# Attention on one core: each score matmul paired with a maximum matmul, values in three blocks per two steps, the maximum's PSUM as a ring of four banks

**Profile.** How to read it: one execution, slowest core, us unless ns; L and a number is a source line. 1 busy time by engine, 2 the same in 40 slices (tenths; PEclk the granted TensorE clock), 3 DMA queues, 4 the chain that set the end, 5 groups by cost and what they waited for, 6 DMA issues and landing times. The chain is left out here.

```text
span 6625.4 us, 158271 instructions
## 1 busy us (share of the span) xinstructions
PE 6478.3 (98%) x57104; PEld 3104.0 (47%) x57104; DVE 5736.9 (87%) x6163; ACT 4965.3 (75%) x9045; POOL 512.6 (8%) x535
## 2 busy tenths in 40 slices
PE   7999999979999999999999999999999999999997
PEld 6888888843333333333333333333333333333335
DVE  4555555479999999999999999999999999999992
ACT  3333333318888888888888888888888888888886
POOL 2222222210000000000000000000000000000000
PEclk9999999969999999999999999999999999999999
DMA  2111111111111111111111111111111111111113
GB/s 94 46 45 45 45 45 46 39 28 22 32 32 33 33 34 33 31 29 30 29 30 29 30 29 30 30 29 30 29 30 29 30 33 33 33 33 34 35 50 122
DMA packets 252068, 248.24 MB, mean 37 GB/s; under 512 B 168040, under 2 KB 212840, under 8 KB 244968
## 3 DMA queue, kind: packets, MB, share of 16 engines
q1 hardware_dynamic: 240288, 207.07, 14.1%
q0 software_dynamic: 11024, 30.94, 2.0%
HBM read 159.26 MB, written 76.58 MB: 36 GB/s over the span
## 5 line engine op out<-in xcount | busy, mean ns | idle before, releaser
L963 DVE TENSOR_REDUCE mx<-sc 128x1 f32<-128x1024 f32 x4096 | 5000.4, 1223 | 78.8 <-PE sc L842 46.1
L944 ACT ACTIVATE pr<-st 128x512 f32<-128x512 f32 x8120 | 4410.8, 596 | 610.2 <-PE st L856 341.5
L865 PE MATMUL pv<-pr,vst 128*32 128x256 f32 x32768 | 2617.5, 392 | 24.0 <-ACT oT L933 16.2
L856 PE MATMUL st<-experts 50*128 50x512 f32 x8120 | 2038.5, 498 | 4.6 <-ACT pr L944 3.0
L842 PE MATMUL sc<-experts 48*128 48x512 f32 x8192 | 1655.3, 401 | 36.5 <-DVE mx L963 27.7
L856 PEld LDWEIGHTS st<-experts 50*128 50x128 f32 x8120 | 758.6, 183 | 1681.2 <-ACT pr L944 1674.3
L865 PEld LDWEIGHTS pv<-pr,vst 128*32 128x32 f32 x32768 | 648.9, 108 | 1522.6 <-ACT pr L944 770.0
L842 PEld LDWEIGHTS sc<-experts 48*128 48x128 f32 x8192 | 790.4, 190 | 77.0 <-DVE mx L963 66.2
L433 ACT ACTIVATE gated<-gate 128x512 f32<-128x512 f32 x256 | 152.0, 598 | 632.9 <-PE up L76 632.7
L603 DVE TENSOR_TENSOR hraw<-gated,up 128x512 f32<-128x512 f32 x256 | 173.2, 686 | 433.8 <-ACT gated L433 430.7
L76 PE MATMUL gate<-xT,experts 128*128 128x512 f32 x1536 | 406.7, 401 | 11.6 <-issue 11.6
(11 more groups left out here) (106 smaller groups left out, 1308.2 us busy)
## 6 DMA issues: line engine op xcount, KB each, us to landing
experts<-parts_d SPq DMA_DIRECT2D x372, 256.0 KB, 4.2
parts_d<-part SPq DMA_DIRECT2D x64, 512.0 KB, 3.0
x_in<-in_L_attn_hidden_states SPq DMA_DIRECT2D x16, 512.0 KB, 4.5
v_d<-v_sb SPq DMA_DIRECT2D x32, 256.0 KB, 2.2
vst<-v_d SPq DMA_DIRECT2D x128, 64.0 KB, 2.2
experts<-turned SPq DMA_DIRECT2D x512, 4.0 KB
sums_d<-oT SPq DMA_DIRECT2D x256, 32.0 KB
whole<-sums_d POOLq DMA_DIRECT2D x32, 256.0 KB, 3.0
```

Of the source, the lines that this page charges most:

```text
L856: nc.tensor.matmul(score_bank(at, x + grp), kr[par][r0:r0 + ROWSM, kb * P:(kb + 1) * P], qr[par][r0:r0 + ROWSM, q0:q0 + GT], start=True, s ...
L865: last = nc.tensor.matmul(pv[VC * j:VC * (j + 1), cols], vst[par][:, kb, :], pr[:, (QSUB * kb + j) % PRING, cols], start=(kb == 0 and half ...
L944: nc.scalar.activation(pr[:, (QSUB * kb + j) % PRING, :], score_bank(2 * at + q, x), ACT.Exp).then_inc(st_read, 1)
L963: nc.vector.reduce_max(mx[par][:, u // MAXU, u % MAXU:u % MAXU + 1], sc[g % 2][:, :], AX.X).then_inc(sc_read, 1)
```

**Timings so far.**

- median of 3 runs: 6622.78 us
- the three runs: 6648.15, 6622.78, 6618.87 us
- span of the profiled execution: 6625.4 us
- busy: PE, DVE, ACT, POOL: 6478.3 (98%), 5736.9 (87%), 4965.3 (75%), 512.6 us (8%)
- maxima on DVE, 128x1024: 4096, 5000.4 us busy
- exponentials on ACT, 128x512: 8120, 4410.8 us busy

**Task.**

```python
xn = layernorm(x)                            # x is (2, 4096, 256)
q, k, v = heads of (xn @ Wq.T + bq), (xn @ Wk.T + bk), (xn @ Wv.T + bv)   # 16 heads of 16
scores = einsum('bqhd,bkhd->bhqk', q * SCALE, k)
probs  = softmax(scores, axis=-1)            # with the row's maximum taken off
attn   = einsum('bhqk,bkhd->bqhd', probs, v) @ Wo.T + bo
out = x + attn + mixture_of_experts(xn)      # 8 experts, all computed, weighted by a router
```

**Change tried.**

- PE takes the maxima bank by bank (`max_bank`), in row group 1, and each score in row group 0 (the first maxima, before any score, alternate between the groups). The two are issued one after the other as a pair, and each waits for its own bank. The number of matmuls stays.
- Two `kb` make a round of 8 such pairs. Values are issued for the `kb` two before: 512 columns at once after the third pair, 256 after the sixth and 256 after the eighth.
- `sc` is a ring of four banks. DVE reduces banks 0 and 1 together, then 2, then 3: 6 reductions for a tile of queries in place of 4.
- The extra rows are written for one row group only (except for the last super), so SP issues 4 DMAs in place of 8 for a super.
- PE, ACT and DVE wait on constants and no more on values held relative to a register (`in_turn` in place of `counted`).

The core of the diff:

```diff
-MAXW = 1024
-MAXU = S // MAXW
-UNITS = QT * MAXU
-AHEAD = 16
+BANKS = S // GT
+RINGB = 4
+MAXIMA = 3 * BANKS // RINGB
+AHEAD = 4
...
-        sc = [pb(f"sc{i}", [P, MAXW], F32) for i in range(2)]
+        sc = pb("sc", [P, RINGB * GT], F32)
...
+        def reductions(g):
+            return 3 * (g // RINGB) + (1, 1, 2, 3)[g % RINGB]
...
-            def max_unit(g, u, par, hf):
-                t, k = divmod(u, MAXU)
-                q0 = hf * QH + t * P
-                pe.wait_ge(sc_read, g - 1 + SC_PRE)
-                for grp in range(2):
-                    r0, k0 = 64 * grp, k * MAXW + grp * GT
-                    last = nc.tensor.matmul(sc[g % 2][:, grp * GT:(grp + 1) * GT], qr[par][r0:r0 + TERMS, q0:q0 + P],
-                                            kr[par][r0:r0 + TERMS, k0:k0 + GT], start=True, stop=True)
-                last.then_inc(sc_full, 1)
+            def max_bank(g, t, b, par, hf, grp):
+                r0, q0 = 64 * grp, hf * QH + t * P
+                if g >= RINGB:
+                    pe.wait_ge(sc_read, reductions(g - RINGB))
+                nc.tensor.matmul(sc_bank(g % RINGB), qr[par][r0:r0 + TERMS, q0:q0 + P],
+                                 kr[par][r0:r0 + TERMS, b * GT:(b + 1) * GT], start=True, stop=True).then_inc(sc_full, 1)
...
-            def score_pair(s, kb, j0, par, hf, at):
-                x, final = QSUB * kb + j0, at == SUPERS - 1
-                if not final or x < STB:
-                    pe.wait_ge(st_read, s * SLOTS + x + 2 - STB + READ_PRE)
+            def score(s, x, par, hf, at, grp):
+                final = at == SUPERS - 1
+                if not final or x < STB:
+                    pe.wait_ge(st_read, s * SLOTS + x + 1 - STB + READ_PRE)
...
-                        for half in range(2):
-                            score_pair(s, kb, 2 * half, par, hf, here)
-                            u = 2 * kb + AHEAD + half
-                            to = q + 1 + u // UNITS
-                            if not (last and to >= 2 * heads):
-                                max_unit(UNITS * (s + 1) + u, u % UNITS, to // 2 % RING, to % 2)
-                            if kb == 0:
-                                if not (first and q == 0):
-                                    times_v(s - 1, KB - 1, par if hf else 1 - par, half)
-                                if half and hf == 0:
-                                    pe.wait_ge(v_loaded, (n + 1) * V_LOADS * DMA)
-                            else:
-                                if kb == 1 and half == 0:
-                                    pe.wait_ge(sums_ready, s + 1)
-                                times_v(s, kb - 1, par, half)
+                        for i in range(BANKS):
+                            score(s, BANKS * r + i, par, hf, here, 0)
+                            if not (last and to >= 2 * heads):
+                                max_bank(((s + 1) * QT + t) * BANKS + i, t % QT, i, to // 2 % RING, to % 2, 1)
+                            if i == 2:
+                                values(2 * r, 0, GT)
+                            if i == 5:
+                                values(2 * r + 1, 0, GT // 2)
+                            if i == 7:
+                                values(2 * r + 1, GT // 2, GT)
...
-            def max_unit(g, u, par):
-                dve.wait_ge(sc_full, g + 1)
-                nc.vector.reduce_max(mx[par][:, u // MAXU, u % MAXU:u % MAXU + 1], sc[g % 2][:, :], AX.X).then_inc(sc_read, 1)
+            def maximum(g, t, i, par):
+                c, col = divmod(i, 3)
+                first, n = ((0, 2), (2, 1), (3, 1))[col]
+                dve.wait_ge(sc_full, g + RINGB * c + first + n)
+                nc.vector.reduce_max(mx[par][:, t, i:i + 1], sc_bank(first, n), AX.X).then_inc(sc_read, 1)
```

More of the change, by code:

```diff
@@ L625, in attention_phase @@
         oT = sb("oT", [P, GT], F32)
-        mx = [sb(f"mx{i}", [P, QT, MAXU], F32) for i in range(2)]
+        mx = [sb(f"mx{i}", [P, QT, MAXIMA], F32) for i in range(2)]
         nm = sb("nm", [P, QT], F32)
@@ L717, in first_order @@
         def first_order(g):
[L719 to L722, removed]
+            if g >= QT * BANKS:
+                return divmod(g % (QT * BANKS), BANKS)
+            half, rest = divmod(g, QT * RINGB)
+            return rest // RINGB, half * RINGB + rest % RINGB
         @block.sync
@@ L736, in load_v, with rows @@
                              ).then_inc(v_loaded, DMA)
-            def rows(par, hf):
-                for grp in range(2):
+            def rows(par, hf, groups):
+                for grp in range(groups):
                     r = 64 * grp + TERMS
@@ L762, in _ @@
             wait_alone(sp, max_chain, LINKS_M, passed)
-            rows(0, 0)
+            rows(0, 0, 1)
             def early(piece):
@@ new lines, in score @@
+            def score(s, x, par, hf, at, grp):
+                final = at == SUPERS - 1
+                if not final or x < STB:
+                    pe.wait_ge(st_read, s * SLOTS + x + 1 - STB + READ_PRE)
+                if final and x == STB:
+                    pe.wait_ge(sc_read, reductions(SUPERS * QT * BANKS - 1))
+                if final and x >= WIDE:
+                    pe.wait_ge(st_read, s * SLOTS + x + 1 - WIDE + READ_PRE)
+                kb, j = divmod(x, QSUB)
+                r0, q0 = 64 * grp, hf * QH + j * GT
+                nc.tensor.matmul(score_bank(at, x), kr[par][r0:r0 + ROWSM, kb * P:(kb + 1) * P],
+                                 qr[par][r0:r0 + ROWSM, q0:q0 + GT], start=True, stop=True).then_inc(st_full, 1)
@@ L863, in times_v @@
+            def times_v(s, kb, par, c0, c1):
+                if c0 == 0:
                     pe.wait_ge(st_read, s * SLOTS + QSUB * (kb + 1) + READ_PRE)
                 for j in range(QSUB):
-                    last = nc.tensor.matmul(pv[VC * j:VC * (j + 1), cols], vst[par][:, kb, :], pr[:, (QSUB * kb + j) % PRING, cols],
-                                            start=(kb == 0 and half == 0), stop=(kb == KB - 1), skip_group_check=True)
-                if half:
+                    last = nc.tensor.matmul(pv[VC * j:VC * (j + 1), c0:c1], vst[par][:, kb, :], pr[:, (QSUB * kb + j) % PRING, c0:c1],
+                                            start=(kb == 0 and c0 == 0), stop=(kb == KB - 1), skip_group_check=True)
+                if c1 == GT:
@@ L912, in _, with values @@
-            counted(pe, body)
-            for half in range(2):
-                times_v(SUPERS - 1, KB - 1, RING - 1, half)
+                    def values(kb, c0, c1):
+                        if kb >= 2:
+                            if kb == 2 and c0 == 0:
+                                if hf == 0:
+                                    pe.wait_ge(v_loaded, (n + 1) * V_LOADS * DMA)
+                                if here:
+                                    pe.wait_ge(sums_ready, s + 1)
+                            times_v(s, kb - 2, par, c0, c1)
+                        elif here:
+                            times_v(s - 1, KB + kb - 2, par if hf else 1 - par, c0, c1)
@@ new lines, in body @@
+                    pe.wait_ge(rows_in, (s + 1 + (here == SUPERS - 1)) * ROW_MOVES * DMA)
+                    if here == SUPERS - 1:
+                        for kb in range(KB):
+                            for j in range(QSUB):
+                                score(s, QSUB * kb + j, par, hf, here, j % 2)
+                            values(kb, 0, GT)
+                        continue
+                    for r in range(KB // 2):
+                        t = r + AHEAD
+                        to = q + 1 + t // QT
+                        if hf == 0 and t == QT and not (last and q // 2 == heads - 1):
+                            pe.wait_ge(qk_loaded, (n + 1) * QK_LOADS * DMA)
+                        for i in range(BANKS):
+                            score(s, BANKS * r + i, par, hf, here, 0)
+                            if not (last and to >= 2 * heads):
+                                max_bank(((s + 1) * QT + t) * BANKS + i, t % QT, i, to // 2 % RING, to % 2, 1)
[5 more added lines that the diff above has]
+                                values(2 * r + 1, GT // 2, GT)
@@ L915, in _ @@
+            in_turn(body)
+            for kb in (KB - 2, KB - 1):
+                times_v(SUPERS - 1, kb, RING - 1, 0, GT)
             for g in range(GPB):
@@ L919, in _ @@
                 for t in range(TPG):
-                    last = product(nc, sc[g % 2][:, t * D:(t + 1) * D], [[o_attT(g, hl)[:, k, t * P:(t + 1) * P] for hl in range(2)] for k in range(KC)],
+                    last = product(nc, sc[:, (g % 2 * TPG + t) * D:(g % 2 * TPG + t + 1) * D], [[o_attT(g, hl)[:, k, t * P:(t + 1) * P] for hl in range(2)] for k in range(KC)],
                                    [[v[:, k, :] for v in c.woT] for k in range(KC)])
@@ L944, in body @@
```

(34 more changed lines are left out.)

46 lines of the change are left out of this document (12 added, 34 removed).

**Predicted.** PE was taken to bound the kernel at 4.955 us a round; the change makes it 4.75 (DVE's 4.68 plus 0.07 for rings). Over 1004 rounds that saves 206 us; with small terms, 6423 us, range 6340 to 6590.

**Outcome.** The edit saved 4.2% of the run time.

| | before | after |
|---|---|---|
| median | 6624.28 us (4 runs) | 6349.18 us (4 runs, 6347.73 to 6354.98) |
| ratio | | 0.9581, 95% interval 0.9563 to 0.9600 |
| span of the profiled execution | 6625.4 us | 6346.0 us |

The change makes the kernel 4.2% faster, 275 us. The forecast was 6423 us, 3.0%, and the range of 6340 to 6590 us holds the time, 9 us above its lower end.

What follows compares the result with a forecast made beforehand.

Steps and rivals of the forecast that it cites:

- What bounds the kernel before: Steady state before: PE is the limit, paying for turns between pairs and values, 4.955 us a round; DVE and ACT are not.
- PE's own sum: PE's work in a round of the change, bursts of 3, 3 and 2 pairs plus values: 4.62 us.
- The third pair: Third score-and-maximum pair of a burst on PE: starts 0.235 us behind the second.
- rival B: Third pair costs 0.34 us, by weights not overlapping or waits: PE 4.83 us a round, 6540 us with some waits; chance 0.17.
- DVE's own sum: DVE's six reductions and chain in a round of the change: 4.68 us, 0.06 above PE.
- Rival C: DVE's fixed cost per reduction exceeds 0.060 us; slower, deciding from 0.106 us, 6889 us at 0.15; chance 0.07.
- What the rings add: Waits for sc and st banks in a round: 0.07 us on top of DVE's 4.68, giving 4.75.
- rival A: The forecast itself: 4.69 to 4.85 us a round, 6350 to 6515 us; chance 0.65.
- rival E: Rings cost nothing and the third pair 0.215 us: under 4.69 us a round, 6350 to 6300 us; chance 0.06.
- The small terms: Outside the steady rounds: first maxima +2.6 us, rounds without maxima +2.5, values' lag +1, copy to oT and others 0.
- The four rounds without maxima: Scores go one at a time there: 4.62 us a round in place of about 4.0, +2.5 us.
- Rival D: Score and maximum of a pair come apart waiting for different banks; two such pairs a round: 5.08 us, 6748 us; chance 0.05.

Runs made afterwards that it cites:

- e2: Changed kernel with one more 64-column reduction on DVE for each tile of queries: 6476.69 us.
- e9: Changed kernel with the first two values blocks of a round one pair earlier, and low_part one reduction forward: 6839.71 us.
- e6: Changed kernel with banks 2 and 3 also reduced together, 4 reductions a tile in place of 6: 7203.79 us.
- e4: Kernel before with constant waits (in_turn in place of counted) on three engines: 6641.27 us.
- e7: Kernel before with constant waits on TensorE (PE) alone: 6643.35 us.
- e8: Kernel before with constant waits on ScalarE (ACT) and VectorE (DVE) alone: 6642.63 us.
- e1: Changed kernel with the two banks reduced alone cut to 256 columns, leaving a quarter of the keys out of the maxima: 6250.79 us.

**Why the prediction was right, point by point.**

**What bounds the kernel before:** right. Back in bursts of two the changed kernel returns to 6620 us, the figure worked out from PE's steps.

**PE's own sum, 4.62 us:** right to 0.02; with DVE out of the way the round takes 4.596, and the difference is the rounding of the steps. The third pair, taken at 0.235 us from the ends of the records in the earlier trace rows and not at 0.34, stands 0.23 behind the second. So rival B falls. The weights of the second pair, in the row groups of the first, are loaded while the first pair's matmuls run, whose records go from 3102.38 to 3102.88:

```profile
3102.49 0.19 PEld L852 LDWEIGHTS st<-experts 50*128 50x128 f32 x1
3102.49 0.19 PEld L839 LDWEIGHTS sc<-experts 48*128 48x128 f32 x1
```

The rule of the Trainium skill (TensorE: Matmul & The Clock Gate, Part 3, The mechanism) that a weight load overlaps matmuls in flight only in another row group does not hold here. The same section also names a background weight buffer as a second way to pull a load ahead; no run here tells whether that is at work. What the prediction calls four blocks in the earlier trace rows are two blocks of 256 columns, with two records for each matmul; the 1.00 us is the time of the 512 columns, as it was used.

**DVE's own sum, 4.68 us:** right, 4.685 measured. The fixed cost of 0.060 us, read from a reduction of 64 columns and one of 1024, holds at 512, and as an addition in e2. Rival C falls with it, as does the estimate by the 120 cycles of the Trainium skill's page VectorE: DVE Perf Modes, The TRN2 errata, 0.66 us for 512 columns where the pitch is 0.597 us. The fixed cost was read with one reduction from SBUF and one from PSUM; the two pitches from PSUM alone, 0.597 and 1.131, give 0.063 us.

**What the rings add, 0.07 us:** this is the term that was mis-sized; it is 0.00 to 0.01. The wait that I walked at the fifth pair exists, in nearly every round; that at the third pair of a round shows in 6 of 100. But these waits fall on PE, which has 0.09 us to spare, and DVE, the engine with the sum to lose, is never without a full bank. I had added the waits to DVE's sum although the walk had them on the other engine. 1004 rounds by 0.065 are 65 us of the 74 between forecast and result. So the time came out where the forecast itself did not put it: 4.685 us a round and 6349 us lie just below rival A (4.69, 6350) and at the edge of rival E, rings that cost nothing, which had a chance of 0.06. Only the half of E about the rings came true; its third pair at 0.215 us did not. That the range holds the time is owed to the half step of E that it took in.

**The small terms:** the first maxima take DVE 94.1 us in place of 91.5, the 2.6 expected, and 2.2 of it reach the first exponential. The copy to `oT` cost nothing more. The four rounds without maxima were priced wrongly: by their exponentials they take 4.87 us each before and not about 4.0, and 4.57 after, so they give 1.2 us where they were to cost 2.5. The rest of the difference to the forecast is smaller than what the clock does at the start of the attention.

**Rival D**, pairs that come apart, is real. In the changed kernel, where DVE sets the pace, it costs nothing; in e9 the pairs that come apart make PE's round 5.18 us, 0.58 more than its sum without waits and 0.5 more than the changed kernel's.

**What to carry to other kernels.**

Price every engine by its pitch where nothing holds it back, not by its records, and sum each one over a period; the largest sum is reached if every buffer is free when it is wanted. Waits between two engines cost nothing while they fall on the one with slack, and the same matmuls in another order (e9) or with a later release of a bank (e6) cost here 490 and 855 us, where the whole change brings 275. Matmuls of unlike tilings are worth grouping: each turn between pairs and strips cost about 0.1 us twice here.

**What the runs showed that I had not expected.**

**The clock's return.** During the first maxima PE is granted the lower level, 1.2 GHz (0.50), in both kernels. When the exponentials begin, the full level comes back, but not always equally soon. Before, exponentials from 1474 us on:

```profile
1475.00:1495.00 20.00, 19.65 (x108) 6.43 (x110) 11.30 (x10) 10.46 (x21) 0.00 (x0) 0.50 0.20 41
1495.00:1515.00 20.00, 20.00 (x132) 6.56 (x124) 13.01 (x11) 11.33 (x22) 0.00 (x0) 0.61 0.20 40
```

After, exponentials from 1480 us on:

```profile
1481.00:1501.00 20.00, 20.00 (x140) 8.52 (x144) 18.43 (x25) 16.20 (x32) 0.00 (x0) 0.80 0.28 54
1501.00:1521.00 20.00, 20.00 (x172) 8.12 (x171) 20.00 (x26) 17.90 (x35) 0.00 (x0) 1.00 0.41 80
```

By the shares of the full level in these stretches it is back some 37 us after the first exponential before, and some 9 us after it in the changed kernel. The first super took 94.6 us before and 76.7 after, against 79.3 and 75.0 of their later ones: 15 us more and 2 us more. It is not the order of the work alone: with PE's order of before, e4, e7 and e8 took 87.2, 95.7 and 82.6 us for it, with the clock back after 19, 39 and 9 us. So profiles of kernels that differ only in the form of their waits differ by 13 us at this place. What sets the moment is not shown, and neither is how much of it is in the medians.

**What is left.** e1 shows that 98 us more are to be had if DVE had less to do, and then PE bounds again, at 4.596 us a round. A cheaper way to take the whole maximum was not tried.
